# Small products of a recurrent layer: four column groups for the last 32 columns of the mix layer, the decay's two products in halves by batch row

**Profiler page.** One profiled execution on the slowest core, in us unless ns is written; L12 is line 12 of the kernel. 1 busy time (PEld: TensorE's weight loads), 2 busy tenths in 40 slices (PEclk: granted clock), 3 DMA queues, 4 the chain that ended last, 5 costly groups with the idle time before them and its releaser, 6 DMA issues. The chain is left out here.

```text
span 1034.4 us, 13864 instructions
## 1 busy us (share of the span) xinstructions
PE 947.9 (92%) x5232; PEld 656.7 (63%) x5232; DVE 672.2 (65%) x1143; ACT 306.5 (30%) x470; POOL 300.3 (29%) x196
## 2 busy tenths in 40 slices
PE   3986899999999999999999999999999999989567
PEld 2674478755867578755867578755867578646534
DVE  3326873789448873789478974788458874778340
ACT  2043123441044313431144314331144314232101
POOL 0423321343015431343015431343015431341000
PEclk9697699999999999999999999999999999989768
DMA  9200000000000001300011110000000000000000
GB/s 353 99 0 1 0 2 1 0 1 1 0 0 0 0 1 60 138 2 2 1 41 42 41 43 1 1 1 21 0 0 0 0 22 1 1 0 22 1 1 20
DMA packets 4768, 23.74 MB, mean 23 GB/s; under 512 B 560, under 2 KB 1200, under 8 KB 2544
## 3 DMA queue, kind: packets, MB, share of 16 engines
q1 hardware_dynamic: 4720, 23.08, 5.9%
HBM read 20.98 MB, written 2.10 MB: 22 GB/s over the span
## 5 line engine op out<-in xcount | busy, mean ns | idle before, releaser
L251 POOL TENSOR_TENSOR MX<-MX,XA 128x1024 f32<-128x1024 f32 x40 | 86.8, 2178 | 280.5 <-DVE MX L933 179.0
L283 POOL TENSOR_TENSOR PR<-RB,KB 128x512 f32<-128x512 f32 x80 | 98.6, 1243 | 138.3 <-PE EX L622 57.9
L622 PE MATMUL EX<-PR,CONST 128*128 128x512 f32 x160 | 87.6, 649 | 14.1 <-DVE QB L978 6.8
L978 DVE TENSOR_TENSOR QB<-EX,VB 128x512 f32<-128x512 f32 x112 | 77.0, 688 | 34.7 <-PE EX L622 31.8
L1058 DVE TENSOR_TENSOR ST<-EX,CONST 128x512 f32<-128x512 f32 x64 | 41.9, 687 | 53.8 <-PE EX L632 53.5
L277 POOL TENSOR_TENSOR PR<-RB,KB 128x512 f32<-128x512 f32 x16 | 37.8, 2380 | 126.6 <-DVE SQ L886 90.8
L987 DVE TENSOR_REDUCE RD<-QB 128x64 f32<-128x512 f32 (+2 forms) x104 | 71.4, 686 | 3.6
L310 POOL TENSOR_TENSOR X<-X,MX 128x1024 f32 (+1 forms) x8 | 18.9, 2361 | 175.9 <-DVE MX L1001 175.9
L505 PE MATMUL PT<-MX,Wk 128*128 128x256 f32 x256 | 65.5, 403 | 0.0
L505 PE MATMUL PO<-MX,Wfk 128*128 128x256 f32 x256 | 60.6, 392 | 4.2 <-DVE MX L900 4.2
L514 PE MATMUL PO<-Wo,XM 128*128 128x512 f32 x128 | 59.5, 619 | 4.0 <-DVE XM L1102 4.0
(11 more groups left out here) (132 smaller groups left out, 1800.2 us busy)
## 6 DMA issues: line engine op xcount, KB each, us to landing
Wk<-squares SPq DMA_DIRECT2D x2, 1024.0 KB, 7.3
Wv<-squares SPq DMA_DIRECT2D x2, 1024.0 KB, 8.8
Wr<-squares SPq DMA_DIRECT2D x2, 1024.0 KB, 8.1
Wg<-squares SPq DMA_DIRECT2D x2, 1024.0 KB, 9.0
Wo<-squares SPq DMA_DIRECT2D x2, 1024.0 KB, 11.4
Wfk<-squares SPq DMA_DIRECT2D x2, 1024.0 KB, 12.3
Wfr<-squares SPq DMA_DIRECT2D x2, 1024.0 KB, 13.3
Wfv<-squares SPq DMA_DIRECT2D x2, 1024.0 KB, 14.2
```

The costliest lines, as they stand in the source:

```text
L251: nc.gpsimd.tensor_tensor(mx[:, :, :, :], mx[:, :, :, :], XA[:, :, :, 1:T + 1], ALU.add).then_inc(s["mixed"], 1)
L283: nc.gpsimd.tensor_tensor(o[:, :].rearrange("p (k t s) -> p k t s", t=h, s=h), r.unsqueeze(3).broadcast_to(shape), k.unsqueeze(2).broadcas ...
L622: last = nc.tensor.matmul(EX[c % 2][:, :], HEAD, PR[BUFFER[c]][:, :], start=True, stop=True)
L978: nc.vector.tensor_tensor(out[:, :].rearrange("p (k t s) -> p k t s", t=h, s=h), EX[c % 2][:, :].rearrange("p (k t s) -> p k t s", t=h, s= ...
```

**Old kernel.**

| | before |
|---|---|
| time, median of 3 runs | 1026.38 us (1025.95 to 1028.07) |
| the profiled execution: its own time / its span | 1036.21 us / 1034.4 us |
| TensorE busy (PE) | 947.9 us, 92% |
| TensorE weight loads (PEld) | 656.7 us, 63% |
| VectorE busy (DVE) | 672.2 us, 65% |
| ScalarE busy (ACT) | 306.5 us, 30% |
| GpSimd busy (POOL) | 300.3 us, 29% |
| granted TensorE clock over the span | 0.952 |

**Computes.**

```python
xa = ln(x); sx = shift(xa) - xa
t = tanh((xa + sx * maa_x) @ maa_w1).reshape(b, l, 5, DM)   # mix layer: 512 -> 5 * 32
m = einsum('blfd,fde->blfe', t, maa_w2)                     # five products with 32 rows
xw, xk, xv, xr, xg = (xa + sx * (maa[f] + m[f]) for f in range(5))
w = exp(-exp(time_decay + tanh(xw @ td_w1) @ td_w2))        # 512 -> 64 -> 512
r, k, v = xr @ Wr, xk @ Wk, xv @ Wv;  g = silu(xg @ Wg)
out = scan(s -> k v^T + w s,  r (u k v^T + s))              # 32 heads of 16
x = x + (groupnorm(out) * g) @ Wo
xc = ln(x); sc = shift(xc) - xc
x = x + sigmoid((xc + sc * fr) @ Wfr) * (relu((xc + sc * fk) @ Wfk) ** 2 @ Wfv)
```

**Patch.** The last 32 of the 160 columns of the mix layer (`hidden`) are computed in four pieces of 64 columns of x, each on its own 32 PSUM partitions, in the second bank of PM; four tanh instructions bring them back side by side into TH2, with a semaphore of their own. The decay's first product (`decay_hidden`) writes batch row 0 to partitions 0 to 63 and batch row 1 to 64 to 127, one tanh covers both, and the second product (`decay`) takes each batch row from its half of the partitions into a bank of its own. For this the decay's second matrix is loaded twice, and its two small buffers are no longer shared with others. V's mix (buffer 1) lies in the buffer of the second norm, XC, whose rows are 129 long; the matmuls that read mixes take them by batch row.

```diff
-        LOWB = sb("LOWB", [P, E])
-        MAA2B, DEC2 = LOWB[0:DM, :], LOWB[DD:2 * DD, :]
+        MAA2B = sb("MAA2B", [DM, E])
+        DEC2 = sb("DEC2", [P, E])
...
-        THB = sb("THB", [P, BT])
-        TH2, DTH = THB[0:DM, :], THB[DD:2 * DD, :]
-        MX = [sb(f"MX{i}", [P, G, B, T]) for i in range(4)]
+        TH2 = sb("TH2", [DM, BT])
+        DTH = sb("DTH", [P, T])
+        MX = [XC[:, :, :, 1:T + 1] if i == 1 else sb(f"MX{i}", [P, G, B, T])[:, :, :, :] for i in range(4)]
...
-                sp.dma_start(DEC2, dec2_in[l]).then_inc(s["low_loaded"], 16)
+                for b in range(B):
+                    sp.dma_start(DEC2[b * DD:(b + 1) * DD, :], dec2_in[l]).then_inc(s["low_loaded"], 16)
...
             def hidden_tanh(m):
                 act.wait_ge(s["hid_ready"], m + 1)
-                nc.scalar.activation(TH1[:, :], PM[:, 0:BT], ACT.Tanh)
-                nc.scalar.activation(TH2, PM[0:DM, BT:2 * BT], ACT.Tanh).then_inc(s["hid_tanh"], 1)
+                nc.scalar.activation(TH1[:, :], PM[:, 0:BT], ACT.Tanh).then_inc(s["hid_tanh"], 1)
+                for q in range(QT):
+                    last = nc.scalar.activation(TH2[:, q * TQ:(q + 1) * TQ], PM[q * DM:(q + 1) * DM, BANK:BANK + TQ], ACT.Tanh)
+                last.then_inc(s["hid_g_tanh"], 1)
...
-                nc.scalar.activation(DTH, PM[DD:2 * DD, 0:BT], ACT.Tanh).then_inc(s["dhid_tanh"], 1)
+                nc.scalar.activation(DTH[:, :], PM[:, 0:T], ACT.Tanh).then_inc(s["dhid_tanh"], 1)
...
+                by_group = PM[:, :].rearrange("p (b g t) -> p g b t", b=B, g=G)
                 for g in range(G):
-                    nc.scalar.activation(WT[:, g * BT:(g + 1) * BT], PM[:, g * BT:(g + 1) * BT], ACT.Exp,
+                    nc.scalar.activation(WT[:, g * BT:(g + 1) * BT].rearrange("p (b t) -> p b t", b=B), by_group[:, g, :, :], ACT.Exp,
                                          bias=VEC[:, l, V_TD, g:g + 1]).then_inc(s["act_order"], 1)
...
                 for g in range(G):
-                    last = nc.tensor.matmul(PM[0:DM, BT:2 * BT], MAA1[:, g, P:P + DM], xxx[:, g * BT:(g + 1) * BT],
-                                            start=(g == 0), stop=(g == G - 1))
+                    for q in range(QT):
+                        last = nc.tensor.matmul(PM[q * DM:(q + 1) * DM, BANK:BANK + TQ], MAA1[:, g, P:P + DM],
+                                                xxx[:, g * BT + q * TQ:g * BT + (q + 1) * TQ], start=(g == 0), stop=(g == G - 1))
...
                     if f == F_W:
-                        pe.wait_ge(s["hid_tanh"], m + 1)
+                        pe.wait_ge(s["hid_tanh" if h == 0 else "hid_g_tanh"], m + 1)
...
-                x = flat(MX[MXBUF[F_W]])
+                x = MX[MXBUF[F_W]]
                 for g in range(G):
-                    last = nc.tensor.matmul(PM[DD:2 * DD, 0:BT], DEC1[:, g, :], x[:, g * BT:(g + 1) * BT], start=(g == 0), stop=(g == G - 1))
+                    for b in range(B):
+                        last = nc.tensor.matmul(PM[b * DD:(b + 1) * DD, 0:T], DEC1[:, g, :], x[:, g, b, :], start=(g == 0), stop=(g == G - 1))
...
                 for g in range(G):
-                    last = nc.tensor.matmul(PM[:, g * BT:(g + 1) * BT], DEC2[:, g * P:(g + 1) * P], DTH, start=True, stop=True)
+                    for b in range(B):
+                        last = nc.tensor.matmul(PM_BANKS[b][:, g * T:(g + 1) * T], DEC2[b * DD:(b + 1) * DD, g * P:(g + 1) * P],
+                                                DTH[b * DD:(b + 1) * DD, :], start=True, stop=True)
```

More of the change, by code:

```diff
@@ L32 @@
 XT = B * E
+QT = P // DM
+TQ = BT // QT
 def build(nc, x_in, vec_in, maa1_in, maa2_in, dec1_in, dec2_in, sq_in, st_in, const_in, out):
@@ L176, in build @@
             stats_ready std_ready normed_a normed_c turned_a turned_c weighted_c
-            xxx_ready hid_ready hid_tanh mix_ready mix_r_ready mix_g_ready mix_scaled mixed
+            xxx_ready hid_ready hid_tanh hid_g_tanh mix_ready mix_r_ready mix_g_ready mix_scaled mixed
             dhid_ready dhid_tanh k_ready v_ready r_ready g_ready dec_ready
@@ L211, in low @@
                 sp.dma_start(MAA2[:, :], maa2_in[l, 0:P, :]).then_inc(s["low_loaded"], 16)
-                sp.dma_start(MAA2B, maa2_in[l, P:P + DM, :]).then_inc(s["low_loaded"], 16)
+                sp.dma_start(MAA2B[:, :], maa2_in[l, P:P + DM, :]).then_inc(s["low_loaded"], 16)
                 sp.dma_start(DEC1[:, :, :], dec1_in[l]).then_inc(s["low_loaded"], 16)
-                sp.dma_start(DEC2, dec2_in[l]).then_inc(s["low_loaded"], 16)
+                for b in range(B):
+                    sp.dma_start(DEC2[b * DD:(b + 1) * DD, :], dec2_in[l]).then_inc(s["low_loaded"], 16)
             sp.dma_start(X[:, 0:XT], x_in[:, 0:XT]).then_inc(s["x_first"], 16)
@@ L505, in square @@
                         last = nc.tensor.matmul(out_ps[:, go * BT:(go + 1) * BT], w[:, gi, go * P:(go + 1) * P],
-                                                rhs[:, gi * BT:(gi + 1) * BT], start=(gi == 0), stop=(gi == G - 1))
+                                                rhs[:, gi, :, :], start=(gi == 0), stop=(gi == G - 1))
                 if G - 1 in groups:
@@ L513, in by_rows @@
                     for g in range(G):
-                        last = nc.tensor.matmul(out_ps[:, b * E:(b + 1) * E], lhs[:, g * BT + b * T:g * BT + (b + 1) * T], w[:, g, :],
+                        last = nc.tensor.matmul(out_ps[:, b * E:(b + 1) * E], lhs[:, g, b, :], w[:, g, :],
                                                 start=(g == 0), stop=(g == G - 1))
@@ L542, in hidden @@
             def hidden(m, l):
-                pe.wait_ge(s["low_loaded"], (l + 1) * 5 * 16)
+                pe.wait_ge(s["low_loaded"], (l + 1) * 6 * 16)
                 pe.wait_ge(s["xxx_ready"], m + 1)
@@ L548, in hidden @@
                 for g in range(G):
-                    last = nc.tensor.matmul(PM[0:DM, BT:2 * BT], MAA1[:, g, P:P + DM], xxx[:, g * BT:(g + 1) * BT],
-                                            start=(g == 0), stop=(g == G - 1))
+                    for q in range(QT):
+                        last = nc.tensor.matmul(PM[q * DM:(q + 1) * DM, BANK:BANK + TQ], MAA1[:, g, P:P + DM],
+                                                xxx[:, g * BT + q * TQ:g * BT + (q + 1) * TQ], start=(g == 0), stop=(g == G - 1))
                 last.then_inc(s["hid_ready"], 1)
             def mix(m, f):
-                w2, th = (MAA2[DM * f:DM * f + DM, :], TH1[DM * f:DM * f + DM, :]) if f < 4 else (MAA2B, TH2)
+                w2, th = MAA2[DM * f:DM * f + DM, :], TH1[DM * f:DM * f + DM, :]
                 for h in range(2):
                     if f == F_W:
-                        pe.wait_ge(s["hid_tanh"], m + 1)
+                        pe.wait_ge(s["hid_tanh" if h == 0 else "hid_g_tanh"], m + 1)
                     else:
@@ L567, in mix_r_g @@
                 halves_of = ((F_R, 0, EX[0], MAA2[DM * F_R:DM * F_R + DM, :], TH1[DM * F_R:DM * F_R + DM, :], s["mix_r_ready"]),
-                             (F_G, 1, EX[1], MAA2B, TH2, s["mix_g_ready"]))
+                             (F_G, 1, EX[1], MAA2B[:, :], TH2[:, :], s["mix_g_ready"]))
                 if step == 0:
@@ L590, in project @@
                 pe.wait_ge(s["mixed"], m * NF + f + 1)
-                square(out_ps, W[name], flat(MX[MXBUF[f]]), s[done], groups)
+                square(out_ps, W[name], MX[MXBUF[f]], s[done], groups)
             def decay(m):
@@ L746, in tile @@
                 pe.wait_ge(w_loaded["Wo"], (l + 1) * 16)
-                by_rows(PO, flat(XM), W["Wo"], s["wo_ready"])
+                by_rows(PO, XM, W["Wo"], s["wo_ready"])
                 if nxt:
@@ L765, in tile @@
                 pe.wait_ge(w_loaded["Wfk"], (l + 1) * 16)
-                square(PO, W["Wfk"], flat(MX[0]), s["fk_ready"], HALVES[0])
+                square(PO, W["Wfk"], MX[0], s["fk_ready"], HALVES[0])
                 if nxt:
                     sum_pairs(m, 2, 4)
-                square(PO, W["Wfk"], flat(MX[0]), s["fk_ready"], HALVES[1])
+                square(PO, W["Wfk"], MX[0], s["fk_ready"], HALVES[1])
                 if nxt:
@@ L775, in tile @@
                 pe.wait_ge(w_loaded["Wfr"], (l + 1) * 16)
-                by_rows(PM, flat(MX[1]), W["Wfr"], s["fr_ready"], (0,))
+                by_rows(PM, MX[1], W["Wfr"], s["fr_ready"], (0,))
                 if nxt:
                     sum_pairs(m, 5, 6)
-                by_rows(PM, flat(MX[1]), W["Wfr"], s["fr_ready"], (1,))
+                by_rows(PM, MX[1], W["Wfr"], s["fr_ready"], (1,))
                 if nxt:
```

**Effect.** The kernel now needs 1.8% less time.

The changed kernel takes 1008.39 us (median of 4 runs, 1007.48 to 1009.35), against 1026.16 us for the kernel before beside it (4 runs): a ratio of 0.9822, interval 0.98 to 0.9845. In a second measurement it took 1007.76 us against 1028.6 us, 0.9789 (0.9755 to 0.9824). It is faster, by 17.8 us in the first measurement and 20.8 in the second, about 2%.

What follows compares the result with a forecast made beforehand. TensorE was taken to bound the kernel where the change acts. Savings of 2.65 us a tile, 19.2 us in all with the first tile, less 1.9 given back, took 1026.4 to about 1009; predicted 1009.5 us, between 1003 and 1019.

Steps and rivals of the forecast that it cites:

- TensorE bounds the part, so its savings count nearly in full: Where the change acts, TensorE is busy 117.5 of 120 us; savings there count nearly in full if other engines keep up.
- Groups on different columns or rows run side by side: On TensorE, 32 instructions of 128 columns in four column groups took 1.08 us, so four run in the time of one.
- Decay's two products in halves: First product falls from 1.94 to about 1.05 us in two column groups, second from 1.99 to about 1.05 in two row groups.
- Mix layer, 1.91 to 1.05 us: The mix layer's last 32 columns fall from 1.91 us to between 0.6 and 1.1; 1.05 taken, saving 0.85 a tile.
- VectorE moves forward with TensorE behind the mix layer: VectorE's busy stretch behind the mix layer begins with a 1.32 us wait for TensorE, so it moves forward with it.
- 0.2 us a tile given back at two waits: TensorE arrives earlier at the mask before the states' products and at the copy of K, losing about 0.2 us a tile.
- The four small tanh instructions cost nothing, and V's mix in the norm's buffer neither: The tanh instructions lie beside other TensorE work; V's mix in the norm's buffer only changes strides, counted as nothing.
- 1.5 us in the first tile, 0.5 us lost to the larger load: First tile, before the loop, saves perhaps 1.5 us more; loading 128 KB more at the start costs about 0.5 us.
- The way to a slower end: Column-group switches cost gaps, V's strided matmuls run a few per cent slower, halves run in turn: about 1031 us; slower: 0.05.

**Why the prediction was right.**

The change makes the kernel faster because three small TensorE products, which had used a quarter or half of the array's columns or rows, now run in pieces beside each other on the engine that bounds every steady tile. They shrank from 1.84, 1.87 and 1.92 us to 0.58, 1.03 and 1.18 (start to start), and a tile from 115.9 to 113.4 us: 12.53 us in the five tiles in which the clock is granted in full. The parts were run by themselves: the mix layer's column groups gave 6.30 us of it, the decay's halves with V's buffer moved 6.26, V's buffer alone none. The time was forecast at 1009.5 us, between 1003 and 1019, and measured at 1008.4 and 1007.8.

- **TensorE bounds the part, so its savings count nearly in full.** Right. It was busy 117.5 of 120 us before and after. A tile lost 2.51 us of the 2.85 that its three products lost.
- **Groups on different columns or rows run side by side.** Right, and it is the cause: with the same 32 short instructions in one column group, the mix product took 1.90 us again and the kernel 1019.8 us. The Trainium skill states the rule in "TensorEngine Tiling (Array Packing)", Key Properties: different tiles can execute their weight loads and matmuls in parallel. The traces agree, 0.58 us against 1.90.
- **Decay's two products in halves, 1.94 to 1.05 and 1.99 to 1.05 us, so 0.9 us a tile each.** Close for the first (1.09, 0.84 us a tile where nothing waits), hopeful for the second (1.16, 0.74 us a tile).
- **Mix layer, 1.91 to 1.05 us, since 32 instructions have to be issued however short they are.** This term was mis-sized: it takes 0.65 us. The issue of 32 instructions was no floor at 1.05 us; it went at a rate of 18 ns an instruction (0.58 / 32). The gain is 1.26 us a tile, not 0.85. The range that the prediction gave for the product, 0.6 to 1.1, held it; the choice inside it was wrong. The only product with 32 instructions in four groups that it had to go by, 1.08 us, had 128 columns in each instruction, twice as many, and did not tell the issue from the streaming.
- **VectorE moves forward with TensorE behind the mix layer.** Right: it followed by 1.27 us. Its wait of 1.32 us there is used up, so a still shorter product would move VectorE no further at this place; what it would be worth to the kernel no run shows.
- **0.2 us a tile given back at two waits: for the mask that VectorE puts on the states, and for ScalarE's copy of K out of the PSUM buffer that V's product needs.** Right in kind and too low: 0.34 us a tile. About 0.26 of it is the mask, 0.33 to 0.46 us of idle time in three of five steady tiles and none in two. The copy of K takes 0.05 more: in the same three tiles TensorE idles 0.10 us in front of V's product, which starts 1.26 us after the decay's second product instead of 1.18. The other 0.03 is not accounted for. With the halves of the decay run one after the other that product takes 1.64 us, and the idle time in front of V's product is gone.
- **The four small tanh instructions cost nothing, and V's mix in the norm's buffer neither.** Right: TensorE waits for the mix layer's tanh once in the whole run, 0.5 us against 0.7 before, and with the buffer moved alone five tiles took 579.73 us against 579.64.
- **1.5 us in the first tile, 0.5 us lost to the larger load.** The first looks too small. In the first tile the granted clock is lower (0.80 in the first 130 us of the kernel before, 0.82 in the changed one), and from start to start the three products and the mix layer of the second tile lose some 5.5 us there (2.1 from the first mix product to what its tanh releases, 3.46 to 1.37 us; 1.4 and 0.7 in the decay's products, 3.33 to 1.91 and 1.92 to 1.18; 1.3 in the second tile's mix layer). The cost of the load did not show: TensorE's first product behind it still waits for VectorE, 5.16 us both times. How much of the 5.5 us reaches the end is open, since two profiles without any of these savings differed by 5.2 us at the end of the first tile.
- **The way to a slower end: a gap at each switch of column group, slower matmuls on V's strided mix, and halves that run one after the other, about 1031 us.** It did not come. With four column groups the instructions follow each other every 18 ns, V's matmuls took 385 ns at both layouts, and even with the halves of the decay put one after the other, which did slow them (1.51 and 1.64 us), the kernel took 1014.7 us, against 1028.6 for the kernel before.

The total was met partly because misses cancelled, and that part is luck: more from the mix layer and perhaps the first tile, less from both products of the decay, more lost at the two waits.

The first measurement gave 17.8 us and the second 20.8. The changed kernel was the same in both (1008.4 and 1007.8 us), the kernel before was not (1026.2 and 1028.6), and fifteen more runs of it lay between 1024.1 us at a mean clock of 0.967 and 1036.3 at 0.952. So the gain of the whole kernel is known to some 3 us only. In the changed kernel the mean clock does not order the runs (1009.2 us at 0.966, 1007.5 at 0.957), so that the clock alone makes the scatter is not shown.

**What to carry to other kernels.**

Look for matmuls whose output uses only 32 or 64 partitions, or whose contraction is only 32 or 64 long, on a TensorE that bounds: cut their columns so that the pieces fall into different column or row groups, and alternate the pieces instruction by instruction. With the halves of the decay one after the other only half of its gain was left. Make room for the copies of the operands where it costs nothing, as here by reusing a buffer whose strides no matmul felt. Then look at what the bound engine reaches sooner: the next wait takes its share.

**What the runs showed of the hardware that was not expected.**

Thirty-two matmul instructions of 64 columns in four column groups go at one per 18 ns (0.58 us), each with its weight load, while in one column group they need 59 ns each (1.90 us); so the four groups bring a factor of 3.3. Two halves that do not alternate still overlap where they meet: sixteen instructions took 1.51 us in most tiles, alternating 1.03, and the first instruction of the second half started ahead of the last three of the first half.

GpSimd's addition of V's mix took 2.36 us in the buffer with rows of 129 and 2.18 in the dense one. That the rows are the reason is not shown: another addition of the same size, with dense buffers alone, takes 2.36 us in both kernels. TensorE bounds the steady tiles, and the five took no longer for it (579.73 us against 579.64).
